# Last layer norm: the deviation from ACT's square root and one Heron step on DVE, in place of POOL's power

**Profiler page.** How to read it: one execution, slowest core, us unless ns; L and a number is a source line. 1 busy time by engine, 2 the same in 40 slices (tenths; PEclk the granted TensorE clock), 3 DMA queues, 4 the chain that set the end, 5 groups by cost and what they waited for, 6 DMA issues and landing times.

```text
span 478.1 us, 20473 instructions
## 1 busy us (share of the span) xinstructions
PE 400.8 (84%) x8282; PEld 265.7 (56%) x8282; DVE 372.2 (78%) x995; ACT 326.3 (68%) x778; POOL 276.9 (58%) x443
## 2 busy tenths in 40 slices
PE   7588998899899989989998988789589987894870
PEld 2355555455455446445545545337489876793760
DVE  7787779989989988998998999877967765640391
ACT  5176776875876876876777766775779987870055
POOL 7023243435844854756646666786777777777173
PEclk9999999999999999999999999999879999997996
DMA  6537587745553554355365241133443433320653
GB/s 202 165 111 221 156 273 227 206 138 136 147 169 122 135 174 143 113 166 174 88 193 147 82 135 39 32 90 99 120 139 104 109 95 87 90 77 22 223 195 110
DMA packets 77500, 65.18 MB, mean 136 GB/s; under 512 B 12102, under 2 KB 71757, under 8 KB 77408
## 3 DMA queue, kind: packets, MB, share of 16 engines
q1 hardware_dynamic: 68240, 55.01, 39.3%
q0 software_dynamic: 4512, 8.54, 5.5%
q10 hardware_dynamic: 4656, 0.34, 0.7%
HBM read 36.88 MB, written 25.46 MB: 130 GB/s over the span
## 4 chain that ended last, share of the span: by engine, by line
PE 39%; DVE 22%; ACT 11%; issue 9%; DMA 9%; POOL 6%; ACTq 2%; SPq 0%; DVEq 0%; POOLq 0%
PE psum L951 13%; DVE nmax L1351 10%; PE psum L1038 10%; ACT probs L808 7%; PE psum L985 6%; POOL o_dram L759 4%; PE psum L1210 3%; PE psum L1193 3%; DMA o_dram<-probs,xs 3%; DMA experts<-o_dram 3%; DMA xs<-xs_dram 3%; ACTq L853 2%; ACT xr L940 1%; PE psum L1185 1%; PE psum L998 1%
## 5 line engine op out<-in xcount | busy, mean ns | idle before, releaser
L808 ACT ACTIVATE probs<-psum 128x512 f32<-128x512 f32 x320 | 182.6, 598 | 67.0 <-PE psum L951 54.9
L1351 DVE TENSOR_REDUCE nmax<-psum 128x2 f32<-128x1024 f32 (+7 forms) x256 | 181.0, 747 | 24.9 <-PE psum L998 24.5
L691 POOL TENSOR_SCALAR_AFFINE_SELECT probs<-probs 128x512 f32<-128x512 f32 x186 | 84.7, 484 | 107.8 <-ACT probs L808 106.5
L951 PE MATMUL psum<-qst,kst 128*32 128x512 bf16 (+3 forms) x2048 | 119.9, 301 | 10.7 <-ACT probs L808 8.2
L985 PE MATMUL psum<-kst,qst 128*32 128x512 bf16 (+7 forms) x2048 | 99.4, 289 | 4.8 <-DVE nmax L1351 2.9
L759 POOL DMA_INDIRECT o_dram<-probs,xs x77 | 77.6, 1008 | 26.5 <-issue 18.0
L1038 PE MATMUL psum<-probs,vst 128*32 128x512 f32 (+3 forms) x1024 | 80.2, 433 | 0.0
L951 PEld LDWEIGHTS psum<-qst,kst 128*32 128x32 bf16 x2048 | 44.3, 96 | 61.8 <-ACT probs L808 41.6
L998 PE MATMUL psum<-bmask,bident 128*32 128x64 bf16 (+2 forms) x1280 | 65.8, 199 | 0.2 <-issue 0.2
L985 PEld LDWEIGHTS psum<-kst,qst 128*32 128x32 bf16 x2048 | 46.9, 98 | 23.6 <-DVE nmax L1351 5.3
L998 PEld LDWEIGHTS psum<-bmask,bident 128*32 128x32 bf16 x1280 | 35.0, 98 | 14.1 <-issue 0.4
(11 more groups left out here) (221 smaller groups left out, 654.0 us busy)
## 6 DMA issues: line engine op xcount, KB each, us to landing
kst<-dk SPq DMA_DIRECT2D x62, 128.0 KB, 3.0
qst<-dq SPq DMA_DIRECT2D x31, 256.0 KB, 3.1
xs<-xs_dram SPq DMA_DIRECT2D x77, 66.0 KB, 1.9
experts<-o_dram SPq DMA_DIRECT2D x7, 512.0 KB, 4.6
dk<-k SPq DMA_DIRECT2D x7, 384.0 KB, 3.0
dq<-q SPq DMA_DIRECT2D x7, 384.0 KB
xT_sb<-in_xT SPq DMA_DIRECT2D x8, 256.0 KB
xTv_sb<-in_xT SPq DMA_DIRECT2D x8, 256.0 KB, 4.5
```

The source lines that it names most:

```text
L691: pool.affine_select(out=view, in_=view, compare_op=ALU.is_ge, fill=0.0, base=0, pattern=[[0, view.shape[1]], [1, P]], channel_multiplier= ...
L808: act.activation(probs[:, c % 2, p, kk * T:(kk + 1) * T], ps_t[:, k % 2, :], ACT.Exp, scale=SCALE).then_inc(S["exp_done"], 1)
L951: last = pe.matmul(out[32 * g:32 * g + 32], stationary[:, 32 * g:32 * g + 32], moving, skip_group_check=True, **flags)
L1351: last = dve.tensor_reduce(nmax[:, c, 2 * t:2 * t + 2], ps[:, :, at:at + TWO * (t + 1)], AX.X, ALU.max, negate=True)
```

**Starting point.**

| what | us |
|---|---|
| time, median of 3 | 483.22 (482.83 to 483.31) |
| the profiled execution's own time | 479.84 |
| its span in the profile | 478.1 |
| first load of expert results for the last stage issued at | 442.99 |
| ACT's first and last scaling start | 458.2 and 472.6 |
| busy: PE, DVE, ACT, POOL | 400.8, 372.2, 326.3, 276.9 |

**Reference program.**

```python
x = _layernorm(x + attention(x))
probs = softmax(x @ gate_w.T)
w, top2_i = ...                                    # two experts of each token, weights normalised
moe = w[:, 0:1] * out0 + w[:, 1:2] * out1          # out: gelu(x @ w1 + b1) @ w2 + b2 of that expert
h = jnp.clip(x + moe, -100.0, 100.0)
x = _layernorm(x + h)                              # (v - mean(v)) / sqrt(var(v) + 1e-5), over the 128 features
```

**Modification.** POOL now adds the residual of all eight batches and does nothing else in this stage. After the aggregates of a batch DVE writes v = (variance + 1e-5)/4. ACT takes the root r of v (128x4). DVE then computes v/r + r, which is one step of Heron's rule for the root of 4v, and the reciprocal of that is the scale; the negative mean times the scale is the offset. Each batch is handled by itself. On DVE the order of a lap q is clip of q, factors of q-2, moments of q-1; on ACT the root of q+1 stands ahead of the scaling of q. One ACT root of a constant is issued ahead of the loop. Lines in parentheses sum up code.

```diff
-        SPREADS = ((0, 1), (2, 3), (4, 5), (6,), (7,))
-        POOL_ADDS = {0: 0, 2: 0, 4: 1}
 # POOL: all eight adds, and nothing else
-            (POOL_ADDS' adds; for each of SPREADS: variance + EPS, -mean, power -0.5, product)
+            for q in range(B):
                 pool.wait_ge(S["clipped"], q + 1)
                 rows = xr[:, q * T:(q + 1) * T]
-                pool.tensor_tensor(rows, rows, fin[:, q % FIN, :], ALU.add).then_inc(S["residual_pool"], 1)
+                pool.tensor_tensor(rows, rows, fin[:, q % FIN, :], ALU.add).then_inc(S["residual"], 1)
 # ACT
+            act.activation(fin_root[:, 3, 0:1], fin_eps[:], ACT.Sqrt)
+            def root(q):
+                act.wait_ge(S["fin_terms"], q + 1)
+                act.activation(fin_root[:, q % 4, :], fin_var[:, q % 4, :], ACT.Sqrt).then_inc(S["fin_rooted"], 1)
+            root(0)
             for q in range(B):
-                act.wait_ge(S["fin_off"], 1 + [q in these for these in SPREADS].index(True))
+                if q + 1 < B:
+                    root(q + 1)
+                act.wait_ge(S["fin_off"], q + 1)
                 for n in range(NQ):
                     ...
 # DVE
+            dve.memset(fin_eps[:], EPS)
...
+            def moments(g):
+                dve.wait_ge(S["residual"], g + 1)
+                if g >= 2:
+                    dve.wait_ge(S["fin_aggr"], NQ * (g - 1))
+                (four bn_stats, four bn_aggr, as before)
+                dve.wait_ge(S["fin_aggr"], NQ * (g + 1))
+                if g >= 4:
+                    dve.wait_ge(S["fin_rooted"], g - 3)
+                dve.tensor_scalar(fin_var[:, g % 4, :], fin_mv[:, g % 4, :, 1], 0.25, EPS / 4, ALU.mult, ALU.add
+                                  ).then_inc(S["fin_terms"], 1)
+            def factors(g):
+                root, var, rs, off = (t[:, g % 4, :] for t in (fin_root, fin_var, fin_rs, fin_off))
+                dve.wait_ge(S["fin_rooted"], g + 1)
+                link = linker(S["fin_link"], 4 * g)
+                link(dve.reciprocal(fin_inv[:], root))
+                link(dve.tensor_tensor(fin_quot[:], var, fin_inv[:], ALU.mult))
+                link(dve.tensor_tensor(fin_std[:], fin_quot[:], root, ALU.add))
+                if g >= 4:
+                    dve.wait_ge(S["fin_ready"], 2 * (g - 3))
+                link(dve.reciprocal(rs, fin_std[:]))
+                dve.scalar_tensor_tensor(out=off, in0=fin_mv[:, g % 4, :, 0], scalar=-1.0, in1=rs, op0=ALU.mult, op1=ALU.mult
+                                         ).then_inc(S["fin_off"], 1)
-            for q in range(B + 1):
+            for q in range(B + 2):
                 if q < B:
                     dve.wait_ge(S["summed"], q + 1)
                     dve.tensor_scalar(fin[:, q % FIN, :], psum[:, q, :], 100.0, -100.0, ALU.min, ALU.max).then_inc(S["clipped"], 1)
-                (statistics and aggregates of batch q - 1; the add of batch q where POOL does not do it)
+                if q >= 2:
+                    factors(q - 2)
+                if 1 <= q <= B:
+                    moments(q - 1)
```

More of the change, by code:

```diff
@@ L206, in post_ln_attention_moe @@
         fin_mv = sb("fin_mv", [P, 4, NQ, 2])
+        fin_root = sb("fin_root", [P, 4, NQ])
+        fin_var = sb("fin_var", [P, 4, NQ])
+        fin_eps = sb("fin_eps", [P, 1])
+        fin_inv = sb("fin_inv", [P, NQ])
+        fin_quot = sb("fin_quot", [P, NQ])
+        fin_std = sb("fin_std", [P, NQ])
         fin_rs = sb("fin_rs", [P, 4, NQ])
@@ L229, in post_ln_attention_moe @@
             xsT_filled xsT_copied w_copied h_filled gelu_done y_filled y_copied
-            diag_ready summed clipped residual_pool residual_dve fin_stats fin_aggr fin_terms fin_rstd fin_off
+            diag_ready summed clipped residual fin_stats fin_aggr fin_terms fin_rooted fin_link fin_off
             fin_ready
@@ L767, in _ @@
             pool.wait_ge(S["xr_copied"], 16 * B)
-            def add_rows(q):
+            for q in range(B):
                 pool.wait_ge(S["clipped"], q + 1)
                 rows = xr[:, q * T:(q + 1) * T]
-                pool.tensor_tensor(rows, rows, fin[:, q % FIN, :], ALU.add).then_inc(S["residual_pool"], 1)
[L773 to L793, removed]
+                pool.tensor_tensor(rows, rows, fin[:, q % FIN, :], ALU.add).then_inc(S["residual"], 1)
         @block.scalar
@@ L1702, in _ @@
             dve.wait_ge(S["xr_copied"], 16 * B)
-            for q in range(B + 1):
+            def moments(g):
+                dve.wait_ge(S["residual"], g + 1)
+                if g >= 2:
+                    dve.wait_ge(S["fin_aggr"], NQ * (g - 1))
+                for n in range(NQ):
+                    dve.bn_stats(fin_st[:, g % 2, n, :], xr[:, g * T + P * n:g * T + P * n + P]).then_inc(S["fin_stats"], 1)
+                for n in range(NQ):
+                    dve.wait_ge(S["fin_stats"], NQ * g + n + 1)
+                    dve.bn_aggr(fin_mv[:, g % 4, n, :], fin_st[:, g % 2, n, :]).then_inc(S["fin_aggr"], 1)
+                dve.wait_ge(S["fin_aggr"], NQ * (g + 1))
[3 more added lines that the diff above has]
+                                  ).then_inc(S["fin_terms"], 1)
@@ L1704, in _ @@
+            for q in range(B + 2):
                 if q < B:
-                    rows = xr[:, q * T:(q + 1) * T]
                     dve.wait_ge(S["summed"], q + 1)
                     dve.tensor_scalar(fin[:, q % FIN, :], psum[:, q, :], 100.0, -100.0, ALU.min, ALU.max).then_inc(S["clipped"], 1)
[L1708 to L1723, removed]
@@ L1724, in _ @@
-                if q < B and q not in POOL_ADDS:
-                    dve.wait_ge(S["clipped"], q + 1)
-                    dve.tensor_tensor(rows, rows, fin[:, q % FIN, :], ALU.add).then_inc(S["residual_dve"], 1)
+                if q >= 2:
+                    factors(q - 2)
+                if 1 <= q <= B:
+                    moments(q - 1)
 _NAMES = ['x', 'xT', 'WqT', 'bq', 'WkT', 'bk', 'WvT', 'bv', 'WoT', 'bo', 'gateT', 'w1', 'b1T', 'w2', 'b2']
```

**Predicted.** DVE was taken as the limit: six 2.8 us laps from 453.15 reach 470.0, the last batches' DVE work 472.2, ACT's scalings 475.6 against 473.06. That is 2.6 us more, or about 3.4 at 0.21 us a step: 486.0 us, range 484.6 to 487.8.

**Outcome.** The edit cost 0.72% of the run time.

The changed kernel takes 486.5 us, median of 8 (485.99 to 487.17), against 483.25 us before (8 runs): ratio 1.0072, 95% interval 1.0061 to 1.0083. That is slower by 3.25 us.

The account below looks back on a forecast made before the run.

Parts of the forecast that it names:

- the end of ACT's last scaling: Last stage on ACT: scalings of batches 6 and 7 end at 475.6 us, where before it was 473.06.
- the rest behind it: End of the kernel, behind ACT's last scaling: the last store is as before.
- the forecast's sum: Last stage: six DVE laps, the last batches' work and ACT's last scalings come to 2.6 us more than before.
- That DVE becomes the limit: Last stage: DVE's 2.8 us lap exceeds ACT's 1.6 us of scaling and POOL's 1.27 us add.
- That the loads paced the later batches before: Last stage before the change: loads paced the later batches; after it they stop mattering.
- The lap of 2.8 us: DVE, every batch of the last stage: 1.66 + 0.25 (variance) + 0.9 (five factor operations) = 2.8 us.
- That ACT scales its last two batches only behind the last root: ACT's end: root of batch 7 precedes scaling of batch 6; root and both scalings take 0.3 + 3.1 us.
- That the last scaling and its store end the kernel, with the same time behind the scaling as before: Kernel's end: ACT's scalings and the final store close it; the last store is as before.
- The forecast's rival: DVE's small operations 0.1 us apart: lap 2.26 us, scalings end near 471.7, time 481.9 us; faster by over 0.2%: 0.06.

**Why the time came out at 486.5 us.**

The forecast was 486.0 us in a range of 484.6 to 487.8, and 486.5 us were measured. Direction and total were right; two steps of the sum were not. Counted from the stage's first load, the end of ACT's last scaling was forecast 6.2 us too early and the rest behind it 2.7 us too long, and 2.7 us of the traces' difference do not appear in the times. These three nearly cancel, so that the total came so close was luck.

**The main cause, which the forecast did not have: POOL's add holds up a product on DVE.** The change lets POOL add every batch's residual, 1.27 us each, and puts the first product of the Heron step on DVE right beside it. In the six laps with an add beside it the product takes 1.25 us, and 0.16 us in the two without: 6 times 1.09, some 6.5 us. With the order of two calls on DVE swapped, so that statistics run beside the add, the product is back at 0.16 us, the lap falls from 3.83 to 2.85 us, and the kernel takes 481.14 us: 5.4 us less than the changed kernel; its ratio to the kernel before is 0.9954 (0.9922 to 0.9987), where that of the changed kernel is 1.0072. So the stall is more than the whole loss in time. Without it the last scaling still ends 2.7 us later behind the first load than before the change (32.8 against 30.1 us), which is what the forecast's sum gave (2.6 us); the end of the program is shorter by as much, and the stage is 35.1 us as before. With all adds moved on to DVE, the limiting engine, the lap falls to 3.36 us although DVE has 0.6 us more to do, and the kernel takes 484.65 us (ratio 1.0029, 0.9998 to 1.0061). The page "SBUF — State Buffer" of the Trainium skill, section "Who interferes with whom", states that a "DVE instruction with two SBUF inputs contends with a GpSimd instruction that reads SBUF" and that the second one to issue waits for the first to end. The changed kernel's trace agrees: the add starts 0.04 us ahead of the product and ends 0.02 us ahead of it. Two pairs of instructions in other traces do not fit that order; they stand under what the runs showed of the hardware. In the kernel before, a clip that reads PSUM, statistics or aggregates ran beside POOL's adds, and none of them was held. But the kernel before showed the same conflict the other way round: a small operation of POOL took 0.59 us beside DVE's residual add, and 0.24 us otherwise.

**That DVE becomes the limit: right.** A lap, DVE's work from one clip to the next, grew beyond ACT's 1.6 us of scaling, and from the third clip on none waits for PE's sums and so for the loads. That the loads paced the later batches before was overstated: one clip behind the first two, that of batch 5, had waited, for 0.69 us.

**The lap of 2.8 us: wrong, it is 3.83 us.** The forecast summed clip and moments (1.66 us), the variance (0.25 us) and five small operations (0.9 us). These terms were nearly right: taking the stall of 1.09 us off, 2.74 us remain. What failed is the assumption that POOL's 1.27 us matter only by being shorter than the lap. From the first load to the last scaling's end 2.6 us more were forecast and 8.8 us were measured (30.1 to 38.9 us).

**That ACT scales its last two batches only behind the last root: right.** The last eight scalings start at 481.05, 0.12 us behind the start of the root of batch 7, and take 3.17 us; the factors of batch 7 end meanwhile at 482.15.

**That the last scaling and its store end the kernel, with the same time behind the scaling as before: wrong by 2.7 us.** The store itself did not change: it lands 1.8 us behind the last scaling before and 1.9 us after. But before the change it did not end the kernel: the last store had landed at 474.9 of 478.1 us, and the end waited for POOL, whose drain ends 7.1 us after its last operation. The changed kernel frees POOL sooner relative to the stores, and only 2.3 us lie behind the last scaling instead of 5.0. Both directions were tried: one late memset on POOL lengthens the changed kernel to 492.41 us, and leaving out POOL's last four operations in the kernel before shortens its stage from 35.1 to 33.2 us with ACT's part unchanged (time 481.19 us, ratio 0.993 to 1.0009). So the change got 2.7 us back for a reason that has nothing to do with the root.

**The forecast's rival,** a faster kernel because dependent small operations would start 0.1 us apart, did not come: they start 0.20 us apart.

**What stays open.** In the traces the stage grew by 6.0 us, and the times by 3.25 us (2.9 to 4.0). The stage of the kernel before was 35.1, 35.5 and 35.2 us in three traces, so it is not a chance of one. That of the changed kernel is from one trace; the kernel with the late memset, the same up to there, took 38.4 us from the first load to the end of the last scaling, where the changed kernel took 38.9. Ahead of the stage executions differ: the first load is issued between 442.99 and 447.82 us in the eight traces, the kernel before itself at 442.99 and 445.31. The change adds three instructions there. The memset on DVE moved nothing that can be seen (1.0004, 0.9979 to 1.0028); the table load and the root of a constant on ACT, 1.5 us in which ACT had nothing else to do, were not tried alone. Time less stage is 445.4 to 446.6 us in the four kernels with the changed last stage, all of which have ACT's two instructions, and 446.8 to 448.1 us in the four with the old one; whether that has a cause or is the spread of executions, no run tells. Why the times differ by 2.7 us less than the stages was not found. Had time and stage agreed, the forecast of 486.0 would have been about 3 us low.

**What to carry to other kernels.**

Moving work to an idle engine isn't free because it fits into the lap: see which DVE operations with two SBUF inputs run at the same moment, and let a PSUM reader or statistics run there instead. A trace can show the conflict ahead of the change, as an operation on either engine that takes longer than others of its form. At a kernel's end, compare where each engine's drain ends with where the last store lands; what POOL does last can set the end though its result was used long ago. And a total that comes out right says little about its terms, so check each against the trace.

**What the runs showed of the hardware.**

- POOL's drain at the end of the program ended 7.0 to 7.1 us behind POOL's last operation in the traces of the kernel before, of the changed one and of the two that moved POOL's end, whether that operation was a 512-column add (476.49 to 483.5) or a memset of one column (482.60 to 489.6). With all adds on DVE, POOL's last instruction was the issue of an indirect store, and its drain ended 7.0 us behind that (446.45 to 453.4). DVE's drain took 0.20 to 0.28 us.
- An operation on DVE with a single SBUF input can be held too, if for less: the variance of 128x4, a `tensor_scalar`, took 0.28 us when POOL's add ended within it and 0.17 us otherwise. The clips (from PSUM), statistics and aggregates kept 0.66 to 0.68, 0.86 and 0.36 us beside the add. The section "Who interferes with whom" of the page "SBUF — State Buffer" of the Trainium skill names `tensor_scalar` among the operations that can take the shared port pair; these rows agree.
- POOL can be the one that is held. In the kernel before, its `tensor_scalar` of 128x8 took 0.59 us beside DVE's residual add, to 0.10 us behind the add's end, and 0.24 or 0.25 us otherwise:

```profile
463.66 0.66 DVE L1726 TENSOR_TENSOR xr<-xr,qst 128x512 f32<-128x512 f32 x1
463.83 0.59 POOL L781 TENSOR_SCALAR fin_rs<-fin_mv 128x8 f32<-128x8 f32 x1 [1.69 <-DVE fin_mv L1723]
```

Which of the two starts first in the profile does not always tell which is held: in the kernel before with one more memset, POOL's product of 128x8 started at 463.57, 0.05 us ahead of DVE's add, and took 0.78 us instead of 0.20, while the add took its 0.66.
- Not every pair collides. In the kernel before POOL's power, a `tensor_tensor` of 128x8 from SBUF, ran beside DVE's residual add with two SBUF inputs, and the add took its usual 0.66 us. The timeline of the kernel before:

```profile
456.24 1.67 POOL L784 TENSOR_TENSOR fin_rs<-fin_rs,mhalf 128x8 f32<-128x8 f32 x1
...
456.75 0.66 DVE L1726 TENSOR_TENSOR xr<-xr,qst 128x512 f32<-128x512 f32 x1
```

So the hold was seen beside POOL's add of 128x512 and not beside its power, whose 1.67 us are for few elements. By the wording of the same section of the Trainium skill this pair should contend for the whole of POOL's instruction; here the measurement decides. Why the power leaves DVE alone was not tried.
- The chained operations on 128x4 start 0.20 us apart where one takes 0.16 to 0.18 us.
